# Selective scan: dt times xs made by GpSimd in four pieces a unit, the last column kept by a maximum

### Which function is being tuned?

```python
def step(h, inp):
    u_t, dt_t, B_t, C_t = inp
    dA = jnp.exp(dt_t[:, :, None] * A[None])
    h = h * dA + (dt_t * u_t)[:, :, None] * B_t[:, None, :]
    y = jnp.einsum('bdn,bn->bd', h, C_t)
    return (h, y)
...
y = _selective_scan(x, delta, A, Bm, Cm)
y = y + x * D[None, :, None]
y = y * jax.nn.silu(z)
```

### What was edited?

GpSimd makes `w` for the next unit in four instructions of 128x512, behind its work for states 2, 6, 10 and 14, with the wait for the next unit's inputs ahead of the first. VectorE did it between its scans of state 8, and still does it for the very first unit. The last column of the states is written to `state` by a maximum over a range of one element in place of a copy. VectorE's loop no longer needs its last round apart; GpSimd's now does.

```diff
-GATE_AT, WEIGH_AT = 2, 8
+GATE_AT, WEIGH_AT, WEIGH_EVERY = 2, 2, 4
...
             pool.wait_ge(cols_turned, 1)
-            with pool.Fori(0, B) as b:
+            def weigh(b, i, c):
+                if c == 0:
+                    pool.wait_ge(in_loaded[i % 2], 48 * (b * (UNITS // 2) + i // 2 + 1))
+                    pool.sem_inc(passed, 1)
+                pool.tensor_tensor(w[:, i % 2, c], dt[:, i % 2, c], xs[:, i % 2, c], ALU.mult).then_inc(w_done, 1)
+
+            def turn(b, last=False):
                 for i in range(UNITS):
                     pool.wait_ge(w_done, (unit_no(b, i) + 1) * GROUP)
                     for n in range(N_ST):
...
                             .then_inc(input_done, 1)
+                        c, rest = divmod(n - WEIGH_AT, WEIGH_EVERY)
+                        if rest == 0 and 0 <= c < GROUP and not (last and i == UNITS - 1):
+                            weigh(*back(b, i, ROWS)[:2], c)
+
+            with pool.Fori(0, B - 1) as b:
+                turn(b)
+            turn(B - 1, last=True)
...
                 if i < 2:
-                    dve.tensor_copy(state[:, i * GROUP:(i + 1) * GROUP, n], hb[:, n % STATE_SLOTS, :, CHUNK - 1]).then_inc(kept, 1)
-
-            def weigh(b, i, c):
-                if c == 0:
-                    dve.wait_ge(in_loaded[i % 2], 48 * (b * (UNITS // 2) + i // 2 + 1))
-                dve.tensor_tensor(w[:, i % 2, c], dt[:, i % 2, c], xs[:, i % 2, c], ALU.mult).then_inc(w_done, 1)
-
-            def turn(b, first=False, last=False):
+
+                    dve.tensor_reduce(state[:, i * GROUP:(i + 1) * GROUP, n], hb[:, n % STATE_SLOTS, :, CHUNK - 1:],
+                                      AX, ALU.max).then_inc(kept, 1)
+
+            def turn(b, first=False):
...
-                        if n == WEIGH_AT and not (last and i == UNITS - 1):
-                            weigh(*back(b, i, ROWS)[:2], c)
-
+
+            dve.wait_ge(in_loaded[0], 48)
             for c in range(GROUP):
-                weigh(0, 0, c)
+                dve.tensor_tensor(w[:, 0, c], dt[:, 0, c], xs[:, 0, c], ALU.mult).then_inc(w_done, 1)
             turn(0, first=True)
-            with dve.Fori(1, B - 1) as b:
+            with dve.Fori(1, B) as b:
                 turn(b)
-            turn(B - 1, last=True)
```

More of the change, by code:

```diff
@@ L1328, in scan_phase @@
         turned, h_T_done, added, gated = (sem(n) for n in ("turned", "h_T_done", "added", "gated"))
+        passed = sem("passed")
         rows_loaded, cols_turned, cols_done, col_done = (sem(n) for n in ("rows_loaded", "cols_turned", "cols_done", "col_done"))
```

### What did one profiled run look like?

One profiled execution on the slowest core, in us unless ns is written; L12 is line 12 of the kernel. 1 busy time (PEld: TensorE's weight loads), 2 busy tenths in 40 slices (PEclk: granted clock), 3 DMA queues, 4 the chain that ended last, 5 costly groups with the idle time before them and its releaser, 6 DMA issues. The chain is left out here.

```text
span 4820.9 us, 66046 instructions
## 1 busy us (share of the span) xinstructions
PE 4005.4 (83%) x21463; PEld 2626.7 (54%) x21463; DVE 3000.9 (62%) x4185; ACT 2277.2 (47%) x4056; POOL 2001.0 (42%) x968
## 2 busy tenths in 40 slices
PE   8999999999959999799995588888888888794661
PEld 3444444444437777565652467666666667583220
DVE  2553554544442222347778899999999999485115
ACT  1332332323422222244553589889889889231210
POOL 4331331323002222002223688888788788430230
PEclk8999999999979999899997799999999999897885
DMA  3122221130130000322221421231231210565997
GB/s 114 45 54 62 71 60 47 54 88 27 32 120 27 26 35 27 108 78 98 101 80 73 136 79 62 71 105 36 71 105 36 71 71 10 189 223 178 309 314 230
DMA packets 186794, 448.65 MB, mean 93 GB/s; under 512 B 18208, under 2 KB 19872, under 8 KB 185984
## 3 DMA queue, kind: packets, MB, share of 16 engines
q1 hardware_dynamic: 164016, 376.33, 23.2%
q0 software_dynamic: 18256, 60.19, 4.4%
q10 hardware_dynamic: 4224, 8.39, 0.5%
HBM read 266.31 MB, written 127.94 MB: 82 GB/s over the span
## 5 line engine op out<-in xcount | busy, mean ns | idle before, releaser
L1410 POOL TENSOR_TENSOR sc_hb<-sc_w,sc_b_all 128x2048 f32<-128x2048 f32 x256 | 1166.9, 4565 | 247.5 <-PE sc_turn L1477 231.2
L1477 PE MATMUL sc_turn<-sc_ident,sc_hb 128*128 128x128 f32 x4096 | 686.5, 292 | 238.1 <-ACT sc_h_T L1428 100.4
L1438 ACT ACTIVATE sc_decay<-sc_dt,sc_a_neg 128x512 f32<-128x512 f32 x1024 | 747.1, 730 | 162.5 <-DVE sc_hb L1548 147.0
L1428 ACT ACTIVATE sc_h_T<-sc_turn,sc_c_col 128x512 f32<-128x512 f32 x1024 | 737.7, 721 | 17.2 <-PE sc_turn L1477 15.6
L1477 PEld LDWEIGHTS sc_turn<-sc_ident,sc_hb 128*128 128x128 f32 x4096 | 466.6, 146 | 454.2 <-ACT sc_h_T L1428 333.0
L1483 PE MATMUL sc_y_acc<-sc_ident,sc_h_T 128*128 128x128 f32 x4096 | 624.2, 281 | 0.0
L1548 DVE TENSOR_TENSOR_SCAN sc_hb<-sc_decay,sc_hb 128x512 f32<-128x512 f32 x512 | 598.8, 1209 | 26.7 <-ACT sc_decay L1438 19.6
L1548 DVE TENSOR_TENSOR_SCAN sc_hb<-sc_decay,sc_state,sc_hb 128x512 f32<-128x512 f32 x512 | 609.7, 1262 | 0.1
L1483 PEld LDWEIGHTS sc_y_acc<-sc_ident,sc_h_T 128*128 128x128 f32 x4096 | 500.8, 146 | 0.1
L340 ACT ACTIVATE at_probs<-at_sc_T 128x512 f32<-128x512 f32 (+3 forms) x768 | 319.3, 501 | 272.7 <-PE at_sc_T L430 222.8
L517 DVE TENSOR_REDUCE at_part_max<-at_misc 128x1 f32<-128x512 f32 (+3 forms) x512 | 288.1, 588 | 107.8 <-PE at_misc L399 52.0
(11 more groups left out here) (257 smaller groups left out, 7018.9 us busy)
## 6 DMA issues: line engine op xcount, KB each, us to landing
ex_w<-in_w SPq DMA_DIRECT2D x32, 1536.0 KB, 9.4
sc_b_all<-bc_d SPq DMA_DIRECT2D x32, 1024.0 KB, 12.0
ex_w<-in_w SPq DMA_DIRECT2D x32, 768.0 KB, 12.7
at_q_st<-at_high SPq DMA_DIRECT2D x128, 128.0 KB, 3.4
sz_d<-fr_sz SPq DMA_DIRECT2D x64, 256.0 KB, 2.0
xs_d<-fr_xs SPq DMA_DIRECT2D x64, 256.0 KB, 2.1
dt_d<-fr_soft SPq DMA_DIRECT2D x64, 256.0 KB, 2.1
sc_dt<-dt_d SPq DMA_DIRECT2D x16, 1024.0 KB, 5.1
```

Of the source, the lines that this page charges most:

```text
L1410: pool.tensor_tensor(hb[:, n % STATE_SLOTS], w[:, i % 2], b_all[:, i // 2, n].unsqueeze(1).broadcast_to([P, GROUP, CHUNK]), ALU.mult)\
L1428: act.activation(h_T[:, (n * BLOCKS + k) % TURN_SLOTS], turn_b[k % 2][:], ACT.Copy, scale=c_col[:, i // 2, k, n:n + 1]).then_inc(h_T_done, 1)
L1438: act.activation(decay[c % 2][:], dt[:, i % 2, c], ACT.Exp, scale=a_neg[:, i % 2 * GROUP + c, n:n + 1]).then_inc(decay_done, 1)
L1477: last = pe.transpose(turn_b[k % 2][:, c], hb[:, n % STATE_SLOTS, c, k * P:(k + 1) * P], ident[:])
```

### How fast was the old version?

| | before |
|---|---|
| time, median of 3 runs | 4830.65 us (4829.8 to 4840.78) |
| the profiled execution | 4822.39 us, span 4820.9 us |
| PE busy | 4005.4 us (83%) |
| DVE busy | 3000.9 us (62%) |
| ACT busy | 2277.2 us (47%) |
| POOL busy | 2001.0 us (42%) |
| mean granted TensorE clock | 0.917 |
| first and last start of the products of L1539 | 2684.1 and 3982.3 us |

### What happened to the run time?

Run time went up by 3.8%.

| | before | after |
|---|---|---|
| time, median of 4 runs | 4830.23 us (4827.03 to 4840.78) | 5015.01 us (5010.99 to 5021.68) |
| span of the profiled execution | 4820.9 us | 5012.6 us |
| VectorE busy | 3000.9 us | 2876.9 us |
| GpSimd busy | 2001.0 us | 2060.1 us |
| mean granted TensorE clock | 0.917 | 0.906 |

The ratio is 1.038, with a 95% interval of 1.036 to 1.0399: the kernel became 3.8% slower, although VectorE, which bounds the scan phase, has 124 us less to do.

The account below looks back on a forecast made before the run. The prediction took VectorE to bound the scan phase. To the 4830.23 us of before it added 14 x 13.5 = 189 us for units stalled by GpSimd's wait, less some 15 us saved elsewhere: 5005 us, between 4950 and 5050.

Parts of the forecast that it names:

- The rival: Scan phase: GpSimd's extra work, not its early wait, slows the kernel; time then stays near 5015 us; no chance given.
- Who bounds the phase: Scan phase: VectorE bounds, its scans almost without gap, 24.78 us for 21; GpSimd needs 4.57 us per state's input.
- The relief: VectorE in the scan phase: products leave it and copies shrink to short reductions, worth up to 9 us a unit.
- The chain of the stall: GpSimd after state 2's input: waits for next unit's loads, so VectorE stalls some 22 us in 14 units.
- The length of a unit: Scan phase, 16 states with GpSimd's wait: 1.3 + 4.6, about 73.5, 7.1 and 16 make 102.5 us against 89.
- The unit of before: Scan phase before the change: 16 states take about 89 us, from the first and last product by VectorE.
- The term that was mis-sized: Units without the wait for loads: some 15 us saved there.
- the 189 us for the stalled units: The 14 units whose successor has to be loaded: 14 x 13.5 = 189 us added.
- The other side: Loads land before GpSimd's wait matters, the stall vanishes, VectorE stays relieved: about 4700 us; chance of faster 0.05.

### Why was the prediction right, and which term of it was off?

**The main cause.** The kernel got slower because GpSimd now waits for the next unit's inputs right behind its work for state 2 of 16, before they can be there, and VectorE runs out of inputs behind it. With GpSimd's products left as they are, but made from inputs that had long landed, the kernel took 4690.7 us in place of 5015.0: the wait costs 324 us, some 23 for each of the 14 units whose next unit's inputs are still to be loaded. The wait added by itself to the kernel before, with no work moved, cost 311 us (5141.5 us). The rival, that GpSimd's 60 extra products slow the phase, fell: they take 77 us in either kernel, and GpSimd's 1154 + 77 = 1231 us fit beside VectorE's 1283 us (1221 for scans, 42 for gates, 17 for maxima, 3 for the first products). Once the wait came where the inputs had landed, with the pieces behind states 9, 11, 13 and 15, the kernel with all of its work took 4691.4 us.

**Who bounds the phase.** The prediction said VectorE, by scans without a gap, and GpSimd close behind. That held: without the early wait VectorE was idle ahead of its scans for 24 us in all, and the kernel had gained 139 us by what was taken off it. The relief was put at up to 9 us a unit; with the pieces at the later states a unit took 79.4 us against 88.3 before, so 8.9.

**The chain of the stall.** It said that the next unit's loads go into buffers that are first gated, stored and freed, that they land 16 us after the last gate, and that VectorE then waits for one product and one input, some 22 us in all. In the trace after the change the last gate ends at 3298.15, the product starts at 3313.28 (15.1 us), and VectorE goes on after 20.97 us; the 304.8 us of such idle time, less 4.9 at the start of the phase, as before, and 5.9 in the first unit, are 21.0 us for each of 14 units.

**The length of a unit.** It said 5.9 + 73.5 + 7.1 + 16 = 102.5 us. Around 3300 to 3400 us the trace shows 5.8 from the landing to state 3, some 73.2 for fifteen states, 7.2 for state 2 with its gates, and 15.1: 101.3 us, the distance of the stores at 3298.31 and 3399.65. Twelve of the 14 units average 100.9 us. Two of the three that go across the end of a batch took 109.7 and 109.2, an excess that the sum had no term for, and they lift the mean to 102.1 us. So the closeness of 102.5 to 102.1 is partly luck: 1.6 us too much for the usual unit stand against 1.2 us left out. The unit of before was put at 89 us, by a quotient that gives 89.6; the stores give 88.3.

**The term that was mis-sized.** To the 189 us for the stalled units the prediction set 15 us saved in the two units without the stall. Only 2.4 us of this came. The first unit was not free of the wait: the second unit's inputs landed 5.2 us after GpSimd came to them, and VectorE went without work for 5.9 us, so the first store came just 3.6 us earlier (2793.47 against 2797.05). The last unit had neither products nor copies in the kernel before, so it had nothing to save; behind the fifteenth store the span even grew by 1.2 us. A stalled unit, too, took 13.9 us more than one of before, not 13.5, which makes 194 us of the 189.

**How near the total came.** The two errors are of one sign: by the spans of the traces the change cost 191.7 us, where 174 were said. The medians differ by 184.8 us, as the traced execution of the kernel before was 8 us faster than its median. So 5005 us stood against 5015.0, inside the range of 4950 to 5050, and nearer than the terms by themselves were.

**The other side.** The way to a faster kernel was said to end near 4700 us if no wait mattered; the two kernels in which GpSimd makes the products but no longer waits took 4690.7 and 4691.4 us.

### What carries over to other kernels?

When work moves from an engine that lags to one that runs ahead, its waits move in time as well as its instructions: ask when the data land, in the time of the engine that will now wait, and put the first use behind that point. An in-order engine that waits for data of the next unit also holds back its work on this one, and here that wait hung on a gate by the very engine that it starved. Moving the products from states 2, 6, 10, 14 to 9, 11, 13, 15 turned 5015 us into 4691.

### What did the runs show of the hardware?

**A tiny copy can last as long as GpSimd's instruction.** In the kernel before, copies of 128x4 elements took 0.14 us as a rule and up to 3.76. The timelines of VectorE and GpSimd there:

```profile
3146.71 4.50 POOL L1410 TENSOR_TENSOR sc_hb<-sc_w,sc_b_all 128x2048 f32<-128x2048 f32 x1 [1.11 <-PE sc_turn L1477]
...
3147.77 3.48 DVE L1534 COPY sc_state<-sc_hb 128x4 f32<-128x4 f32 x1
...
3175.89 0.69 DVE L1539 TENSOR_TENSOR sc_w<-sc_dt,sc_xs 128x512 f32<-128x512 f32 x1
3176.06 4.90 POOL L1410 TENSOR_TENSOR sc_hb<-sc_w,sc_b_all 128x2048 f32<-128x2048 f32 x1 [0.21 <-PE sc_turn L1477]
...
3177.62 3.89 DVE L1539 TENSOR_TENSOR sc_w<-sc_dt,sc_xs 128x512 f32<-128x512 f32 x1
3181.44 1.21 DVE L1548 TENSOR_TENSOR_SCAN sc_hb<-sc_decay,sc_hb 128x512 f32<-128x512 f32 x1
3182.57 0.66 DVE L1539 TENSOR_TENSOR sc_w<-sc_dt,sc_xs 128x512 f32<-128x512 f32 x1
```

The copy that starts within GpSimd's instruction ends at 3151.25, as GpSimd's does at 3151.21. The product that starts within the next one shown ends at 3181.51, its usual 0.66 us after GpSimd's end at 3180.96, or a little less. That GpSimd instruction had itself started at 3176.06, within a product of 0.69 us that began at 3175.89, and lasted 4.90 us in place of 4.50. The scans, which read the decay from PSUM, ran on beside GpSimd at their 1.2 us. The 128 maxima that stand in the copies' place took 127 to 141 ns in the kernel with that one change, 135 in the median, with GpSimd at work as before, and the kernel took 58.4 us less. The Trainium skill, page "SBUF — State Buffer", section "Who interferes with whom", says that VectorE and GpSimd share a port pair that the first to issue holds for its whole instruction, that a VectorE instruction with two SBUF inputs contends for it with a GpSimd instruction that reads SBUF, that a copy can, and that a `tensor_reduce` on trn2 never does. In these three cases the traces agree.

**GpSimd can be filled nearly to the brim.** With the pieces behind states 9, 11, 13 and 15 GpSimd was busy for 970 us and VectorE for 980 us of the 1000 us from 2900 on. GpSimd made a 128x512 product in 1278 to 1293 ns in the mean beside VectorE's scans. VectorE's own products took 666 ns in the median, but 1416 in the mean and up to 3896, the longest as in the blocking shown above. The Trainium skill, page "Perfetto Trace Analysis", section "Optimizing Scalar/DVE Operations", warns that moving work between these two might not help, as they share a read port. Here it helped: the kernel with the maximum alone took 4771.9 us, the one that has the products on GpSimd too, in the later states, 4691.4. The scans that then fill VectorE hardly slowed beside a busier GpSimd: their 1024 took 1213.0 us in the first of the two and 1214.4 in the second.
